# Attention with a gated quantised FFN on 8 cores: one-row float32 bias matmuls, another order of the first passes, the FFN and the end

## The chip, the cores and the metric

The kernel runs on one Trainium2 chip on 8 cores. Each core takes 2 of the 16 sequences and runs the same program; no core talks to another. The metric is the device time of one execution on the slowest core, in microseconds (us).

## The reference

Each sequence has S = 256 tokens of D = 128 features. `xn` is the layer norm of `x` without scale or shift. The result is `x + s * g`.

```python
qkv = einsum('bsi,oi->bso', xn, w_qkv) + b_qkv        # 16 heads of 8 features
q, k = rope(q), rope(k)
scores = einsum('bhqd,bhkd->bhqk', q, k) / sqrt(8)     # causal mask
attn = exp(scores - rowmax) / (rowsum + 1e-8)
s = einsum('bsi,oi->bso', attn @ v, w_out) + b_out
Wq = clip(round(W / (mean(abs(W)) + 1e-5)), -1, 1)     # for W1 and W2
h = relu(xn @ Wq1.T + b1)                              # 512 wide
g = silu(h @ Wq2.T + b2)
return x + s * g
```

## The kernel before

Everything of a core stays in SBUF. A core has NB = 2 batches (sequences) of T = 2 tiles of 128 tokens. There is no scheduler: each of the blocks `sync` (SP), `tensor` (PE), `vector` (DVE), `scalar` (ACT) and `gpsimd` (POOL) is a queue written out by hand, each queue runs strictly in its order, and semaphores (`wait_ge`) tie them together. What sets the order is therefore the text of each block, with a table of step numbers at the head of the file (`VALUES_STEP`, `HIDDEN_STEP`, `FORWARD_STEP`, `LAG`, ...).

**Front.** SP loads x (two tiles), `pack0` (q and k weights), then `pack1` (W1 and W2) and `pack2` (the rest). PE runs `keep_warm` matmuls (L309) whose result nobody reads, spreads the rope tables (L527), transposes xn (L316), projects q and k of batch 0 (`project`, L329). DVE turns them (L651 to L658) and splits them into a high and a low f16 part (L664, with ACT's L836). PE's `stack` (L337, L339) repeats them through selection matrices into `qk_stack`. DVE sums the absolute weights of W1 and W2 (L676), PE adds these sums over partitions (L549), DVE makes thresholds (L684 to L687) and quantises (L691, L696).

**Units and steps.** The scores of a core are 24 units: NG = 4 groups (a batch's half of the heads) of NU = 6 units. For each unit a *first pass* (L365, and a mask added by L366) makes a bank of scores whose row maximum DVE takes (L709); after 6 units DVE splits the maxima (`shift`, L716, L718), PE transposes them (L375), and ACT writes them as extra rows of `placed` (`place_shift`, L827, twice per group). The *second pass* (L416) makes the scores again, transposed and with the maximum already subtracted; ACT takes the exponential (L875), POOL zeroes the part above the diagonal (`causal`, L1024), and PE weighs the values (`weigh`, L437, twice per group). Step i of the loop runs the first pass of unit i and the second pass of unit i - LAG (LAG = 8), so 8 units are left over for a hand-written end after step 23. The first units of a batch read `qk_stack` with 32 rows; the others wait for 4 DMAs per batch that SP issues (`place_stacks`, L291).

**FFN.** In steps 3 to 6 PE makes the four blocks of the hidden layer (`hidden`, L503, two f16 parts), ACT writes relu twice, as f16 and as float32 (`relu`, L852, L853), and POOL subtracts (`low_h`, L1015) between its `causal` calls 1 to 4. In steps 16 to 19 PE runs `feed_forward` (L519), ahead of which one matmul adds the bias b2 (L515). The bias rows are split by POOL into three bf16 rows (`split_biases`, L971 to L986), which a full matmul with ones adds. ACT takes tanh (L913), DVE makes the gate (L791).

**End.** Per group: `weighted_copy` (L745 or L881), `heads_to_tokens` (L464), `normalise_heads` (L754, L757); per batch: `heads_to_features` (L470), `features_copy` (L749 or L885), `out_project` (L478 for the bias, L481), `gate` (L767, L770), and a DMA of 128 KB. Batch 0 goes through this before the last `weigh`, batch 1 as a whole at the end.

## Time and profile before

| | |
|---|---|
| runs | 64.76 us median of 3 (64.69 to 64.84) |
| the profiled execution | 64.72 us, span of its slowest core 63.0 us |
| spans of the 8 cores | 61.8 to 63.0 us |
| SP issues `pack0` | at 1.80 us; batch 0's projection starts at 7.24 us |
| busy | PE 51.7 us, ACT 39.2, DVE 38.4, POOL 36.6 |

The profile page is that of core 0. The span runs from the first to the last instruction; 1.7 us of the time lie around it. Busy shares are averages over stages; a busy PE includes matmuls that only keep it busy (L309). A matmul's row shows the start, and a duration with some 0.17 us until its result is there, so the distance between starts is what one costs in a queue. DMA-issuing instructions are not counted as busy.

### The profile page before, as it was taken

The numbers are of one execution on the slowest core, as the hardware profiler recorded it, in microseconds if no ns is written. First come the engines' busy times: TensorE is split into PE (matmuls) and PEld (weight loads), VectorE is DVE, ScalarE is ACT, GpSimd is POOL, SyncE is SP. The second block draws the span as 40 slices with busy tenths as digits, with TensorE's granted clock in tenths as the row PEclk, the third lists the DMA queues.
The fourth block names the chain that finished last, engine by engine and source line by source line (L and its number), as shares of the span: only waits on it lengthen the run. The fifth ranks groups of instructions, "written<-read, shape, count | busy, mean of one in ns | idle before, by whom it ended". The sixth has DMA issues, their size and how long they took to land.

```text
span 63.0 us, 1224 instructions; the slowest of 8 cores (61.8 to 63.0 us)
## 1 busy us (share of the span) xinstructions
PE 51.7 (82%) x444; PEld 30.0 (48%) x444; DVE 38.4 (61%) x88; ACT 39.2 (62%) x70; POOL 36.6 (58%) x75
## 2 busy tenths in 40 slices
PE   1999997879999984397879999999598597998600
PEld 0322674555574342285435685775463354644300
DVE  3766279697975677064699467457897213474340
ACT  0812768764245999999879673499996867500000
POOL 5847479906696349898999997011744636600000
PEclk9999999999999999999999999999999999999995
DMA  0782754900770000000059000000000000011002
GB/s 0 178 113 74 241 168 107 215 12 0 155 178 10 0 5 0 0 0 5 5 122 208 3 0 10 0 0 0 0 10 0 0 0 0 0 53 30 0 0 83
DMA packets 2396, 3.13 MB, mean 50 GB/s; under 512 B 317, under 2 KB 1494, under 8 KB 2390
## 3 DMA queue, kind: packets, MB, share of 16 engines
q1 hardware_dynamic: 2354, 3.02, 20.6%
q8 instruction: 3, 0.05, 0.3%
q10 hardware_dynamic: 36, 0.03, 0.3%
q14 instruction: 3, 0.02, 0.1%
HBM read 1.74 MB, written 0.26 MB: 32 GB/s over the span
## 4 chain that ended last, share of the span: by engine, by line
PE 48%; ACT 24%; DVE 19%; issue 3%; DVEq 0%; ACTq 0%
PE misc L309 8%; ACT placed L827 6%; PE pv L437 6%; ACT probs L875 5%; PE scores_q L365 5%; ACT hT_hi L852 4%; ACT hT L853 4%; PE scores_q L366 4%; PE scores_k L416 4%; DVE mneg L709 3%; DVE turned_lo L664 2%; PE scores_k L309 2%; PE tail L464 2%; DVE wabs L676 2%; PE scores_q L329 2%
## 5 line engine op out<-in xcount | busy, mean ns | idle before, releaser
L709 DVE TENSOR_REDUCE mneg<-scores_q 128x2 f32<-128x512 f32 (+1 forms) x24 | 16.3, 688 | 9.8 <-PE scores_q L366 9.8
L1024 POOL TENSOR_SCALAR_AFFINE_SELECT probs<-probs 128x256 f32<-128x256 f32 (+1 forms) x24 | 11.8, 503 | 9.5 <-ACT probs L875 9.2
L875 ACT ACTIVATE probs<-scores_k 128x512 f32<-128x512 f32 x22 | 12.6, 600 | 4.3 <-PE scores_k L416 4.0
L416 PE MATMUL scores_k<-placed 128*128 128x256 f16 (+1 forms) x58 | 8.5, 248 | 2.0 <-ACT placed L827 1.9
L309 PE MATMUL misc<-warm 128*128 128x512 bf16 x21 | 8.5, 506 | 1.3 <-DVE warm L622 1.3
L366 PE MATMUL scores_q<-mask_bf,ident_bf 128*128 128x256 bf16 (+1 forms) x24 | 7.5, 312 | 0.0
L827 ACT COPY placed<-misc 32x1024 f16<-32x1024 f16 x7 | 7.0, 1003 | 0.2
L416 PEld LDWEIGHTS scores_k<-placed 128*128 128x128 f16 x58 | 4.5, 98 | 4.6 <-ACT placed L827 2.4
L437 PE MATMUL pv<-probs,vaug 128*32 128x256 f32 (+1 forms) x112 | 6.0, 332 | 0.0
L365 PE MATMUL scores_q<-qk_stack,placed 128*128 128x256 f16 (+1 forms) x40 | 5.7, 246 | 0.0
L1015 POOL TENSOR_TENSOR hT_lo<-hT,hT_hi 128x512 f16<-128x512 f32 x4 | 4.6, 1156 | 0.0
L943 POOL MEMSET placed<- 128x512 f32 x8 | 3.8, 525 | 1.2 <-DVE xn L641 1.2
L309 PEld LDWEIGHTS misc<-warm 128*128 128x128 bf16 x21 | 2.4, 122 | 3.9 <-issue 2.6
L437 PEld LDWEIGHTS pv<-probs,vaug 128*32 128x32 f32 x112 | 2.9, 109 | 2.6 <-issue 0.6
L365 PEld LDWEIGHTS scores_q<-qk_stack,placed 128*128 128x128 f16 x40 | 3.2, 98 | 1.1 <-issue 0.3
L365 PE MATMUL scores_q<-qk_stack 32*128 32x256 f16 (+1 forms) x24 | 3.5, 245 | 0.2 <-ACT qk_stack L844 0.2
L1000 POOL TENSOR_TENSOR turn_a<-qk_biased,tables 128x256 f32<-128x256 f32 x2 | 1.8, 920 | 2.7 <-ACT qk_biased L866 2.7
L366 PEld LDWEIGHTS scores_q<-mask_bf,ident_bf 128*128 128x128 bf16 x24 | 2.3, 97 | 1.7 <-issue 1.3
L866 ACT ACTIVATE qk_biased<-pv,pack 128x256 f32<-128x256 f32 x4 | 1.7, 474 | 2.0 <-PE pv L329 2.0
L464 PE MATMUL tail<-ident,oT 128*128 128x128 f32 x8 | 1.7, 297 | 1.3 <-ACT oT L881 0.6
L1009 POOL TENSOR_TENSOR turned_lo<-turned,turned_hi 128x256 f16<-128x256 f32 x2 | 1.3, 670 | 2.3 <-ACT turned_hi L836 2.3
L309 PE MATMUL scores_k<-warm 128*128 128x512 bf16 x7 | 2.7, 379 | 0.0
(138 smaller groups left out, 104.9 us busy)
## 6 DMA issues: line engine op xcount, KB each, us to landing
placed<-qk_stack SPq DMA_DIRECT2D x8, 128.0 KB, 2.4
pack<-pack_in SPq DMA_DIRECT2D x1, 512.0 KB, 4.2
placed<-pattern_in SPq DMA_DIRECT2D x4, 128.0 KB, 2.6
pack<-pack_in SPq DMA_DIRECT2D x1, 258.0 KB, 3.9
xs<-x SPq DMA_DIRECT2D x2, 128.0 KB, 3.1
y<-res SPq DMA_DIRECT2D x2, 128.0 KB, 1.9
pack<-pack_in SPq DMA_DIRECT2D x1, 131.0 KB, 4.1
rope_rows<-rope_in ACTq DMA_DIRECT2D x1, 30.0 KB
```

The lines of the kernel that those rows point to most:

```text
L309: nc.tensor.matmul(bank, warm[:, 0:bank.shape[0]], warm[:, :], start=True, stop=True)
L365: nc.tensor.matmul(blocks[:, i, keys], q[:, g, queries], k[:, g, keys], start=i == 0, stop=False)
L366: nc.tensor.matmul(blocks[:, :, queries], ident_bf[:, :], mask_bf[:, :].unsqueeze(1).broadcast_to([P, heads, P]), start=False, stop=True). ...
L416: mm = nc.tensor.matmul(keys_bank(unit)[:, wide * i:wide * (i + 1)], k[:, g, keys], q[:, g, queries], start=True, stop=True)
L437: mm = nc.tensor.matmul(bank[QUAD * g:QUAD * (g + 1), P * tile:S], values_of(T * b + tile, h, jp), p, start=tile == 0 and jp == 0, stop=ti ...
L464: mm = nc.tensor.transpose(tail[:, P * i:P * (i + 1)], oT[:, n, P * i:P * (i + 1)], ident)
L709: nc.vector.tensor_reduce(dst, src, axis=AX_X, op=ALU.max, negate=True).then_inc(max_ready, 1)
L827: nc.scalar.copy(placed[other:other + QUAD, b, jp, m, :, :], misc[own:own + QUAD, :].bitcast(F16)[:, 0:S].unsqueeze(1).broadcast_to([QUAD, ...
L875: nc.scalar.activation(probs[:, n, u // 3, KINDS[u % 3], :], keys_bank(unit), ACT.Exp, scale=SCALE).then_inc(exp_ready, 1)
L943: pool.memset(placed[:, b, jp, m, :, :].rearrange("p g s -> p (g s)").bitcast(F32), 0.0).then_inc(placed_cleared, 1)
L1015: pool.tensor_tensor(hT_lo[:, f, :], hT[:, f, :], hT_hi[:, f, :], ALU.subtract).then_inc(h_lo_ready, 1)
L1024: nc.gpsimd.affine_select(out=view, in_=view, pattern=[[0, heads], [1, P]], compare_op=ALU.is_ge, fill=0.0, base=0, channel_multiplier=-1) ...
```

## The change

It does the following, all in hand-written queue order:

- W1 and W2 come as separate packs; W1's is issued behind `pack0` without a wait. Each has its own sum, gamma matmul and thresholds: W1's before step 0, W2's at steps 5 (sum), 7 (thresholds), 9 and 10 (compare, quantise).
- Both standard deviations are taken ahead of the copies of batch 0; batch 1's first projection runs between the two stacks of batch 0. POOL's `low_x` waits for DVE's two low parts.
- `hidden` runs at steps 2, 3, 4 and 6, all in `second_bank`; the relu of block 1 goes to DVE. Values move to step 5. `feed_forward` moves from step 16 to 13, the gate from step 21 to 19.
- One of the two `place_shift` copies of a group goes from ACT to DVE.
- The second passes of units 13 to 17 run in steps 21 to 23 (before: 13 to 15); `weigh` runs one step earlier.
- Biases are one-row float32 matmuls (`ones[0:1]` by `bias_rows`); POOL's splitting is gone.
- Units 22 and 23 get their causal mask from PE instead of POOL; the last batch is finished per tile of 128 queries, with two output DMAs of 64 KB, the second from ACT's queue.
- Of the 28 keep-warm matmuls (L309) 17 stay: 2 fewer ahead of step 0, 2 fewer beside the first passes, all 4 beside the second passes gone, 3 fewer at the end.

```diff
-HIDDEN_STEP = 3
-HIGH_STEPS = (3, 4)
-BELOW_STEPS = (1, 9)
-QUANTISE_STEPS = (1, 12)
-FORWARD_STEP = 16
-GATE_STEP = 19
-WARM_BESIDE_FIRST = {0: 1, 1: 1, 2: 1, 3: 1, 4: 1, 5: 1}
-WARM_BESIDE_SECOND = {4: 1, 5: 1, 6: 1, 7: 1}
-WARM_UPS = 9
+MASKED_BY_PE = 22
+SECOND_AT = {**{step: (step - LAG,) for step in range(LAG, 21)}, 21: (13, 14), 22: (15, 16), 23: (17,)}
+HIDDEN_AT = {2: 0, 3: 1, 4: 2, 6: 3}
+HIGH_STEPS = (2, 4)
+FORWARD_STEP = 13
+GATE_STEP = 17
+WARM_BESIDE_FIRST = {0: 1, 2: 1, 3: 1, 8: 1}
+WARM_UPS = 8
...
             sp.dma_start(packs[0][:], pack0_in).then_inc(pack_loaded[0], 16)
+            sp.dma_start(packs[QUANT1][:], pack1_in).then_inc(pack_loaded[QUANT1], 16)
             sp.wait_ge(x_loaded[1], 16)
...
-                keep_warm(WARM_BESIDE_SECOND.get(unit, 0), keys_bank(unit))
...
+                if masked:
+                    mm = nc.tensor.matmul(keys_bank(unit).rearrange("p (h q) -> p h q", h=heads)[:, :, 0:P], mask_bf[:, :],
+                                          ident_bf[:, :].unsqueeze(1).broadcast_to([P, heads, P]), start=False, stop=True)
...
+            def add_last_sums(u):
+                n, b, unit = NG - 1, NB - 1, NU * (NG - 1) + u
+                if unit < MASKED_BY_PE:
+                    pe.wait_ge(causal_ready, unit + 1)
+                else:
+                    pe.wait_ge(exp_ready, unit + 1)
+                for i in range(2):
+                    mm = nc.tensor.matmul(pv[QUAD * (2 * (u - 3) + i):QUAD * (2 * (u - 3) + i + 1), 1, 0:S],
+                                          values_of(T * b, head_of(3, 2 * (u - 3) + i), 1),
+                                          probs[:, n, 1, u - 3, S * i:S * (i + 1)], start=False, stop=True)
...
+            def add_last_unit():
+                pe.wait_ge(exp_ready, LAST)
+                for g in range(G):
+                    mm = nc.tensor.matmul(pv[:, 0, SLOT * (2 * g + 1):SLOT * (2 * g + 2)],
+                                          probs[:, NG - 1, 1, 2, P * g:P * (g + 1)],
+                                          vaug[:, NT - 1, 2 * head_of(3, g) + 1, :], start=False, stop=g == G - 1)
...
+            def open_last_projection():
+                pe.wait_ge(exp_ready, LAST - 2)
+                for i in range(T):
+                    nc.tensor.matmul(first_bank[:, i, 0:P], ones[0:1, :], bias_rows[:, D:2 * D], start=True, stop=False)
+            def last_to_features(i):
+                pe.wait_ge(onorm_ready, NG + i)
+                nc.tensor.transpose((misc[:, 0:P], pv[:, 1, 0:P])[i], onorm[:, 1, i, :], ident).then_inc(onT_ps, 1)
+            def last_projection(i):
+                pe.wait_ge(onT_ready, 2 + i)
+                nc.tensor.matmul(first_bank[:, i, 0:P], onT[:, 1, P * i:P * (i + 1)], wout, start=False, stop=True
+                                 ).then_inc(proj_ps, 1)
...
-                    nc.tensor.matmul(tail[:, :], ones_bf[:, :], bias_parts[:, 0:1, :].broadcast_to([P, NT, D]),
+                    nc.tensor.matmul(tail[:, :], ones[0:1, :], bias_rows[:, 0:D].unsqueeze(1).broadcast_to([1, NT, D]),
                                      start=True, stop=False)
...
             transpose_x(1)
-            project(1, (0,))
...
             stack(0, 0, 1, second_bank[:, 0, :])
-            keep_warm(1)
+            keep_warm(1, spare)
+            project(1, (0,))
...
-            def split_biases():
...
             clear_vaug()
+            pool.wait_ge(lo_by_dve, 2)
             low_x(0)
...
-            split_biases()
-            for unit in range(LAST):
+            for unit in range(MASKED_BY_PE):
                 causal(unit)
                 if 1 <= unit < 1 + FB:
                     low_h(unit - 1)
```

**ACT ahead of the first exponential.** This is ACT's queue between the biases of the second batch and the first exponentials (`hT_hi`, `hT` are the two relu outputs, `placed` the maxima's copy, `vaug` the values). Before:

```order
L895 COPY vaug<-tail 128x4x16x8
L852 ACTIVATE hT_hi<-scores_k,pack 128x512
L853 ACTIVATE hT<-scores_k,pack 128x512
L836 CAST turned_hi<-turned 128x256
L852 ACTIVATE hT_hi<-scores_k,pack 128x512
L853 ACTIVATE hT<-scores_k,pack 128x512
L836 CAST turned_hi<-turned 128x256
L852 ACTIVATE hT_hi<-pv,pack 128x512
L853 ACTIVATE hT<-pv,pack 128x512
L852 ACTIVATE hT_hi<-pv,pack 128x512
L853 ACTIVATE hT<-pv,pack 128x512
L827 COPY placed<-misc 32x1024 x2
```

The same place after the change:

```order
L962 ACTIVATE hT_hi<-scores_k,pack 128x512
L963 ACTIVATE hT<-scores_k,pack 128x512
L946 CAST turned_hi<-turned 128x256
L962 ACTIVATE hT_hi<-scores_k,pack 128x512
L963 ACTIVATE hT<-scores_k,pack 128x512
L946 CAST turned_hi<-turned 128x256
L1005 COPY vaug<-tail 128x4x16x8
L962 ACTIVATE hT_hi<-scores_k,pack 128x512
L963 ACTIVATE hT<-scores_k,pack 128x512
L940 COPY placed<-misc 32x1024
```

One relu block (two instructions) and one copy into `placed` have left ACT for DVE.

**PE where the feed-forward begins.** `pv<-probs,vaug` is `weigh`, `tail<-w2q` the feed-forward. Before, at step 16, with a first and a second pass in front:

```order
L365 MATMUL scores_q<-qk_stack,placed 128x256 x2
L366 MATMUL scores_q<-mask_bf,ident_bf 128x2x128
L416 MATMUL scores_k<-placed 128x128 x4
L515 MATMUL tail<-bias_parts,ones_bf 128x512
L519 MATMUL tail<-w2q,hT_hi 128x128
L519 MATMUL tail<-w2q,hT_lo 128x128
```

After the change, at step 13:

```order
L374 MATMUL scores_q<-qk_stack 128x256 x2
L375 MATMUL scores_q<-mask_bf,ident_bf 128x2x128
L430 MATMUL scores_k<-placed 128x128 x4
L454 MATMUL pv<-probs,vaug 32x256 x4
L454 MATMUL pv<-probs,vaug 32x128 x4
L569 MATMUL tail<-bias_rows,ones 128x512
L573 MATMUL tail<-w2q,hT_hi 128x128
L573 MATMUL tail<-w2q,hT_lo 128x128
```

The bias matmul and the feed-forward stand three steps earlier, directly behind the first `weigh`.

**The end of PE's queue.** Before, from the first half of the last `weigh` (its weighted sums go to `pv`) to the last projection:

```order
L437 MATMUL pv<-probs,vaug 32x256 x4
L437 MATMUL pv<-probs,vaug 32x128 x4
L464 MATMUL tail<-ident,oT 128x128 x2
L450 MATMUL pv<-probs,vaug 32x256 x4
L450 MATMUL pv<-probs,vaug 32x128 x4
L309 MATMUL misc<-warm 128x512 x2
L464 MATMUL tail<-ident,oT 128x128 x2
L309 MATMUL misc<-warm 128x512 x2
L470 MATMUL tail<-ident,onorm 128x128 x2
L309 MATMUL misc<-warm 128x512
L478 MATMUL tail<-bias_parts,ones_bf 128x256
L481 MATMUL tail<-pack,onT 128x128 x2
```

After the change, from the transposes of batch 0 behind that half (`misc<-ident,onorm` first) on:

```order
L507 MATMUL misc<-ident,onorm 128x128 x2
L501 MATMUL tail<-ident,oT 128x128 x2
L467 MATMUL pv<-probs,vaug 32x256 x4
L526 MATMUL scores_q<-bias_rows,ones 128x128 x2
L515 MATMUL scores_k<-bias_rows,ones 128x256
L518 MATMUL scores_k<-pack,onT 128x128 x2
L478 MATMUL tail<-ident,oT 128x128
L478 MATMUL pv<-ident,oT 128x128
L487 MATMUL pv<-vaug,probs 128x16 x4
L318 MATMUL scores_k<-warm 128x512
L531 MATMUL misc<-ident,onorm 128x128
L318 MATMUL scores_k<-warm 128x512
```

Batch 0's transposes and projection, which stood ahead of that half, now stand behind it; the last unit's values are added after the transposes to tokens instead of before, and the two halves of the last batch go separately.

## Rows read from the trace of the kernel before

**Rows 1.** The page's busy line: busy us, share of the span, instructions

```profile
PE 51.7 (82%) x444; PEld 30.0 (48%) x444; DVE 38.4 (61%) x88; ACT 39.2 (62%) x70; POOL 36.6 (58%) x75
```

**Rows 2.** PE in order of time: start us, us, name, shapes, count [idle before]

```profile
11.24 0.27 PE L337 MATMUL tail<-turned_hi,select 128*128 128x256 f16 x1 [0.19 <-DVE turned_lo L664]
12.90 0.27 PE L337 MATMUL scores_k<-turned_hi,select 128*128 128x256 f16 x1 [0.41 <-DVE turned_lo L664]
14.38 0.39 PE L365 MATMUL scores_q<-qk_stack 32*128 32x256 f16 x2
14.70 0.28 PE L366 MATMUL scores_q<-mask_bf,ident_bf 128*128 128x256 bf16 x1
15.78 1.03 PE L329 MATMUL pv<-xnT,pack 128*128 128x256 f32 x4
...
17.51 1.05 PE L490 MATMUL tail<-pack,xnT 128*128 128x128 f32 x8
...
22.06 0.38 PE L365 MATMUL scores_q<-qk_stack,placed 128*128 128x256 f16 x2
22.28 0.27 PE L366 MATMUL scores_q<-mask_bf,ident_bf 128*128 128x256 bf16 x1
36.73 0.39 PE L515 MATMUL tail<-bias_parts,ones_bf 128*128 128x512 bf16 x1
```

**Rows 3.** The chain that ended last, front: start us, us, what

```profile
1.26 4.02 PE misc L309 x9
...
11.86 0.90 DVE turned_lo L664
12.76 1.20 DVE wabs L676 x2
```

**Rows 4.** The same chain, middle: ACT from its first relu to its first exponentials

```profile
19.84 0.69 ACT hT_hi L852
20.53 0.58 ACT hT L853
21.11 0.29 ACT turned_hi L836
...
26.24 1.00 ACT placed L827
...
27.27 1.09 ACT probs L875 x2
```

**Rows 5.** PE by stretch: busy, granted clock, DMA share, GB/s

```profile
24.40:26.30 1.90, 0.03 (x1) 1.00 0.00 0
...
61.00:63.00 2.00, 0.00 (x0) 0.62 0.22 66
```

**Rows 6.** The same chain, end: last weigh to last result

```profile
54.30 0.79 PE pv L437 x16
...
60.21 0.42 DVE res L770
```

**Rows 7.** POOL in order of time: low_x, the first causal, the first behind low_h

```profile
10.90 1.57 POOL L992 TENSOR_TENSOR xnT_lo<-xnT,xnT_hi 128x256 f16<-128x256 f32 x2
...
29.64 0.77 POOL L1024 TENSOR_SCALAR_AFFINE_SELECT probs<-probs 128x256 f32<-128x256 f32 x2
36.63 1.94 POOL L1024 TENSOR_SCALAR_AFFINE_SELECT probs<-probs 128x512 f32<-128x512 f32 x4
```

**Rows 8.** DVE in order of time: copies and small operations

```profile
10.57 0.42 DVE L664 TENSOR_TENSOR turned_lo<-turned,turned_hi 128x256 f16<-128x256 f32 x1
...
48.26 0.69 DVE L738 COPY placed<-misc 32x1024 f16<-32x1024 f16 x1 [0.38 <-PE misc L385]
```

**Rows 9.** DMA issues: KB each, us to landing

```profile
pack<-pack_in SPq DMA_DIRECT2D x1, 258.0 KB, 3.9
```

**Rows 10.** Chain of waits: one feed-forward block of eight matmuls, behind its bias

```profile
37.12 0.45 PE tail L519 x8
```

**Rows 11.** Weight loads of the last projections, grouped by form

```profile
L481 PEld LDWEIGHTS tail<-pack,onT 128*128 128x128 f32 x8 | 1.1, 192 | 0.0
```

More of the change, by code:

```diff
@@ L72, in attention_ffn_gate @@
     columns = widths(S, 4 * D)
-    F = columns[WEIGHTS]["w1"]
+    F = columns[QUANT1]["w1"]
     FB = F // P
@@ L95, in attention_ffn_gate @@
         packs = [sb(f"pack{n}", [P, sum(c.values())]) for n, c in enumerate(columns)]
-        first, weights, late = [named(tile, c) for tile, c in zip(packs, columns)]
+        first, quant1, quant2, late = [named(tile, c) for tile, c in zip(packs, columns)]
         wqk, bqk = first["wqk"].rearrange("p (w d) -> p w d", d=D), first["bqk"]
-        w1, w2 = weights["w1"], weights["w2"]
+        w1, w2 = quant1["w1"], quant2["w2"]
         b1, wout, wv, bv, sum_eps = [late[n] for n in ("b1", "wout", "wv", "bv", "sum_eps")]
@@ L546, in _ @@
             stack(0, 1, 1, first_bank[:, 1, :])
-            pe.wait_ge(ones_made, 1)
-            pe.wait_ge(abs_ready, 2)
-            nc.tensor.matmul(misc[:, 0:2], ones[:, :], wabs[:, :], start=True, stop=True).then_inc(gamma_ps, 1)
+            gamma(0)
             pe.wait_ge(casts_made, 2)
@@ L771, in gate @@
                                   ALU.add).then_inc(res_ready, 1)
+            turn(0)
+            add_turns(0)
+            turn(1)
+            low(0)
+            add_turns(1)
+            low(1)
+            absolute(0)
+            stack_copy(0, 1, first_bank[:, 1, :])
+            thresholds(0)
             for step in range(LAST):
@@ L775, in _ @@
                 if step == 0:
-                    thresholds()
+                    compare(0)
+                    quantise(0)
+                if HIDDEN_AT.get(step) == 1:
+                    dve.wait_ge(pack_loaded[LATE], 16)
+                    relu(1)
+                if step == GAMMA_STEP:
+                    thresholds(1)
                 for n in range(NG):
@@ L881, in weighted_copy @@
                 nc.scalar.activation(oT[:, n, :], pv[:, n % 2, 0:S], ACT.Identity, bias=sum_eps).then_inc(oT_ready, 1)
-            def features_copy(b):
-                act.wait_ge(onT_ps, b + 1)
-                nc.scalar.activation(onT[:, b, :], tail[:, 0:S], ACT.Identity, bias=bv).then_inc(onT_ready, 1)
             for step in range(1, LAST):
-                if HIDDEN_STEP <= step < HIDDEN_STEP + FB:
-                    relu(step - HIDDEN_STEP)
-                if LAG <= step:
-                    exponential(step - LAG)
+                if HIDDEN_AT.get(step) in (0, 2, 3):
+                    relu(HIDDEN_AT[step])
+                if step == LAST - 2:
+                    place_shift(NG - 1, 0)
+                for unit in SECOND_AT.get(step, ()):
+                    exponential(unit)
                 if step == VALUES_COPY_STEP:
@@ L913, in _ @@
                     nc.scalar.activation(th[:, :], tail[:, :], ACT.Tanh, scale=0.5).then_inc(tanh_ready, 1)
-            exponential(16)
-            exponential(17)
-            weighted_copy(1)
-            for unit in range(18, 22):
+            for unit in range(18, LAST):
                 exponential(unit)
-            features_copy(0)
-            exponential(22)
-            exponential(23)
+            for i in range(T):
+                act.wait_ge(onT_ps, 2 + i)
+                nc.scalar.activation(onT[:, 1, P * i:P * (i + 1)], (misc[:, 0:P], pv[:, 1, 0:P])[i], ACT.Identity, bias=bv
+                                     ).then_inc(onT_ready, 1)
+            act.wait_ge(res_ready, 3)
+            act.dma_start(out.rearrange("b (i p) d -> b p i d", p=P)[1][:, 1, :], res[:, 1, P:S]).then_inc(late_stored, 16)
+            act.wait_ge(late_stored, 16)
         @block.gpsimd
```

317 lines of the change are left out of this document (173 added, 144 removed).

## The prediction

> **What bounds the kernel now.** I read four views in this order. The page's head: the span is 63.0 us, and no engine is busy throughout; PE has the most, 51.7 us [rows 1]. So the end is set by a chain that changes engines, and the chain of waits has to be read by stretch. In it four stretches follow one another.
>
> Front, to the first unit at 14.38 [rows 2]: PE's keep-warm matmuls, nine in 4.02 us, hold up the transposes behind them; later DVE's second `turned_lo` takes 0.90 and the two weight sums 1.20 [rows 3].
>
> Middle, to the first exponential at 27.27: ACT is on the chain without a gap from its first relu at 19.84, through eight relu passes of some 0.58, start to start, two casts of 0.29, and two copies into `placed` of 1.00 each [rows 4]. Everything behind waits for it: PE did 0.03 us between 24.40 and 26.30 [rows 5].
>
> Steady part, to the first half of the last `weigh` at 54.30 [rows 6]: PE is the nearest to full, but ACT, DVE and POOL take turns. POOL lies close to it: from its first `causal` at 29.64 to the one behind the last `low_h` at 36.63 it works without a pause [rows 7], and the feed-forward, which needs all `low_h`, begins at 36.73 [rows 2].
>
> End, 54.30 to the last result at 60.63 [rows 6]; then the output DMA to 63.0.
>
> **The change, stretch by stretch.** Costs of operations are distances between starts.
>
> Front. One keep-warm fewer ahead of the rope matmul is worth 0.45 (4.02 / 9 [rows 3]): the transposes, and all of the turn behind them, come 0.45 earlier. The other one fewer is hidden, as `project` waits for ACT's copy. ACT makes batch 1's copy behind the first cast instead of ahead of it, some 0.3 more, so the first stack begins at about 10.45 instead of 11.24 [rows 2]. POOL's `low_x` (1.57) began at 10.90 [rows 7], and DVE's low part took 0.42 just before that and 0.90 in its shadow [rows 3, 8]; with the added wait I take 0.42. That makes the low part ready at 11.55, but PE is now behind: four pairs 0.87, one keep-warm 0.22, and the moved projection 0.86 (1.03 less 0.17 [rows 2]) put the second stack at 12.4 against 12.90 [rows 2], -0.5. The second weight sum (0.60 [rows 3]) no longer lies ahead of the gamma matmul: -0.25 more. **Unit 0 at 13.65, -0.75.** The earlier W1 transfer of 256 KB is hidden unless it slows `pack0`, which landed 3.9 us behind its issue [rows 9] at 1.80, so at 5.7; the projection now wants it at about 6.8 (7.24 - 0.45), 1.0 later.
>
> Middle. PE does unit 0, a keep-warm, unit 1, the projection (0.86), unit 2, a keep-warm and then hidden block 0; the values' 0.89 (1.05 less 0.17 [rows 2]) and unit 3 are no longer ahead of it. DVE has W1 quantised at 16.35, before PE asks at 16.8. So the first relu runs at 17.4, not 19.84. From there ACT has three relu blocks of 1.15, two casts of 0.29, the values' copy of 0.5 and one `placed` copy of 1.00: 5.5, and now it waits for PE: about 0.75 for hidden block 2 (step 4) and 0.25 for block 3 (step 6, behind the values). It is free at 24.05. DVE takes relu block 1 in two operations (estimate 1.15, as ACT's), the second weight sum 0.60 and its `placed` copy 0.69 [rows 8], ready at 23.2, hidden behind ACT. **First exponential at 24.05: -2.45, and -3.2 in all.**
>
> Steady part. POOL's splitting of the biases is gone, so `causal` 0 starts when exponential 0 is done, at 24.8. The stretch of five `causal` and four `low_h` is the same 7.0 us (36.63 - 29.64 [rows 7]), so the last low part is there at 31.85. But the feed-forward now stands at step 13, which PE reaches at about 31.1: PE waits 0.75, with the second passes of units 6 and on queued behind it, hence ACT too. The bias matmul: no row shows one row of float32. Lower bound 0.22 (L515's 0.39 less 0.17 [rows 2]); upper bound: float32 costs 0.86 for 2 x 256 columns [rows 2], and narrow matmuls cost more around them: a pair with 32 rows takes 0.32 to the next start, with 128 rows 0.22 [rows 2], so 0.1 at each change of height, 1.05 in all. I take 0.95, nearest to the float32 row. Then 31.85 to the last `weigh`'s first half: bias 0.95, feed-forward 1.8, first passes 14 to 23 3.95, second passes 6 to 23 with two masks 4.3, five `weigh` of 0.79 3.95, five small transposes 1.25; 16.2 us of PE, and where I lay ACT's and DVE's work beside it step by step, 2.1 of waits (mostly steps 21 to 23, where two second passes per step wait for exponentials, and ACT's `placed` copy of the last group stands ahead of two of them). That gives 50.15, 26.1 us behind the first exponential against 27.0 before (54.30 - 27.27). **-0.9, and -4.15 in all at that point.** The pieces: a first pass of two heads 0.33 (0.22 to its mask's start, 0.11 for the mask [rows 2]), of four 0.44, the batch's last one on 32 rows 0.65; a second pass 0.22; a feed-forward block 0.45 [rows 10].
>
> The Trainium skill, "TensorEngine Tiling (Array Packing)", Key Properties, says that changing the tiling mode drains TensorE. It speaks against one-row biases; if a drain is the 0.17 of a result's way, four changes cost 0.7 instead of 0.4. The trace's 0.1 per change decides.
>
> End. Before, from 54.30: 6.3 us. Now PE has behind 50.15: `weigh` 0.79, batch 0's transposes 0.24, group 2's 0.24, the last sums 0.65 (between 0.43, all four side by side, and 0.86), two opening biases 0.45, batch 0's bias 0.43 and projection 0.45, two changes of height 0.2, the two float32 products to tokens 0.43, and the last unit: eight weight loads, between 0.13 each (four overlapped in 0.5) and 0.19 each [rows 11] without overlap, so 1.0 to 1.5; I take 1.0. That is 4.9: 55.0. DVE then: reciprocal and product 0.5 (gate 0 lies ahead but is done), PE transpose 0.3, ACT copy 0.4, projection 0.4, two gates of two 0.3 operations with the first tile's just ahead: 57.6. So the end takes 7.4: **+1.1**, as batch 0's projection moved behind the last second pass. POOL's 0.4 and one long DVE, PE round trip go, and are in this count. The output DMA I leave at 2.4.
>
> Sum: -0.75 - 2.45 - 0.9 + 1.1 = -3.0 (60.63 to 57.6), against the profiled 64.72 (0.04 below the median of 64.76): **61.7 us**.
>
> **Rivals.**
> (a) *The middle's lead is spent in the steady part.* If POOL's stretch runs past 7.0, or PE waits again where DVE (one more operation per group) is late, the lead of 3.2 is given back by another 1.0 to 1.8. For: the waits of 2.1 are my laying out, not a row. Against: PE and ACT both have less to do. Time 62.5 to 63.4, at 62.9.
> (b) *No stall at step 13, shorter end.* Cheap biases (0.22, and 0.1 each at the end) save 0.7 + 0.7, or the waits of steps 21 to 23 vanish: 60.2 to 60.9, at 60.6.
> (c) *The clock falls.* 11 of 28 keep-warms go. The granted clock stayed at 1.00 (2.4 GHz) through the 1.9 us gap at 24.40 and is 0.62 in 61 to 63, after the last matmul [rows 5]. If it falls to 1.2 GHz where PE is the bound, behind PE's wait at step 13, each us there loses 0.5; it takes more than 6 us at the lower level to eat 3.0, and 8 us of it give 61.7 + 4.0 = 65.7, slower than before. The gaps I expect are 1 us, below the one that did no harm. The Trainium skill, "TensorE: Matmul & The Clock Gate", HAM oscillation, has the clock re-throttled by idle gaps; by that rule this is the case that turns the sign.
> (d) *The change doesn't do what it says:* W1's transfer slows `pack0` or x by over 1.0, the front's 0.75 is lost and the relu waits on: 62.4 to 64.9.
>
> **How the numbers follow.** A measurement of this kernel can tell about 0.2% (0.13 us). Forecast 0.60 (61.0 to 62.5), (a) 0.18, (b) 0.10, (c) 0.05, (d) 0.04, and 0.03 for something else. Slower takes (c) and a part of (d) and the rest: 0.07; within 0.2% 0.02; faster 0.91. The range leaves out (c), most of (d), and the outer ends of (a) and (b): 60.3 to 63.1.
>
> **What would show it.** Unit 0's first pass near 13.65; the second `turned_lo` near 0.42; first relu near 17.4; first exponential near 24.05; PE idle in front of the bias matmul at about 31 to 32 with POOL's `low_h` as releaser; the bias matmul's cost to the next start (0.95); the half `weigh` at 50.15; the granted clock at 1.00 throughout; last result at 57.6. It is wrong if the first exponential comes later than 25.5, if the stretch from there to the half `weigh` takes over 27.5, or if the end takes under 6.4.

## The result and the profile after

The changed kernel takes **71.02 us**, the median of 4 runs (70.19 to 74.68), against 64.80 us (64.69 to 65.58) of the kernel before in the same session: **slower, ratio 1.081 [1.067, 1.095]**. The ratio leaves out executions in which the cores of one die ran slower than those of the other, so it lies below that of the medians; the profiled one is among those left out, but the run of 70.19 us, which is not, has nearly the same mean granted clocks (0.912 to 0.970). The forecast was 61.7 us with a range of 60.3 to 63.1, so direction and size are wrong. The profiled execution took 70.4 us; its cores differ more than before (spans 65.0 to 68.7 us, mean granted clock 0.963 to 0.911). I read core 6, which has the shortest span, for the order of events and core 2, the slowest, for the clock.

The head of the page of the kernel after (core 2), busy line and granted clock in 40 slices of the span:

```profile
PE 57.7 (84%) x441; PEld 35.0 (51%) x444; DVE 43.8 (64%) x100; ACT 35.7 (52%) x66; POOL 32.2 (47%) x65
...
PEclk9999999999999999999955555599999999999999
```

Against [rows 1] PE is 6.0 us busier with 3 instructions fewer, DVE 5.4 us busier with 12 more, ACT and POOL less. More busy time with fewer instructions says that PE's got longer, and the second line says why: six slices, 34 to 45 us, at half clock. For DVE the rows below show which got longer.

**Middle.** DVE of the kernel after, core 6, in order of time (start us, us, what); then POOL of the same stretch, and ACT's first exponential:

```profile
20.66 1.27 DVE L783 TENSOR_REDUCE mneg<-scores_q 128x2 f32<-128x512 f32 x2
21.97 2.49 DVE L790 TENSOR_SCALAR mparts<-mneg 128x16 f16<-128x16 f32 x1
24.50 0.18 DVE L792 SCALAR_TENSOR_TENSOR mparts<-mparts,mneg 128x16 f16<-128x16 f16 x1
24.59 0.68 DVE L740 TENSOR_REDUCE wabs<-pack 128x1 f32<-128x512 f32 x1
25.19 0.68 DVE L783 TENSOR_REDUCE mneg<-scores_q 128x2 f32<-128x512 f32 x1
25.90 0.68 DVE L812 COPY placed<-misc 32x1024 f16<-32x1024 f16 x1
```

```profile
21.91 0.67 POOL L1096 TENSOR_TENSOR turned_lo<-turned,turned_hi 128x256 f16<-128x256 f32 x1 [1.45 <-ACT turned_hi L946]
22.52 1.92 POOL L1051 MEMSET placed<- 128x512 f32 x4
28.06 0.41 POOL L1111 TENSOR_SCALAR_AFFINE_SELECT probs<-probs 128x256 f32<-128x256 f32 x1 [3.62 <-ACT probs L987]
```

```profile
27.39 0.60 ACT L987 ACTIVATE probs<-scores_k 128x512 f32<-128x512 f32 x1 [1.25 <-PE scores_k L430]
```

The copy of 16 maxima per partition (L790) takes 2.49 us. It starts in POOL's `turned_lo` and ends at 24.46, POOL's four memsets at 24.44. In the kernel before the same copy took 0.17. It ran at 22.34, where POOL was idle between its two `turned_lo`, with the memsets still to come (core 0, DVE and POOL):

```profile
22.34 0.17 DVE L716 TENSOR_SCALAR mparts<-mneg 128x16 f16<-128x16 f32 x1
```

```profile
21.55 0.67 POOL L1009 TENSOR_TENSOR turned_lo<-turned,turned_hi 128x256 f16<-128x256 f32 x1 [1.54 <-ACT turned_hi L836]
23.01 0.67 POOL L1009 TENSOR_TENSOR turned_lo<-turned,turned_hi 128x256 f16<-128x256 f32 x1 [0.79 <-ACT turned_hi L836]
23.62 1.92 POOL L943 MEMSET placed<- 128x512 f32 x4
```

Behind the long copy stand the weight sum, a row maximum and the `placed` copy, done at 26.58 where the forecast had it ready at 23.2. ACT's own copy ended at 26.13, so DVE is now last, not ACT.

**Steady part.** PE of the kernel after, core 6: the last maxima's transposes ahead of step 13, the bias matmul and the first half of the last `weigh`:

```profile
33.83 0.30 PE L384 MATMUL misc<-ident_h,mparts 128*64 128x128 f16 x2 [0.74 <-DVE mparts L792]
...
36.40 1.12 PE L569 MATMUL tail<-bias_rows,ones 1*128 1x512 f32 x2 [0.73 <-POOL hT_lo L1102]
37.45 0.23 PE L573 MATMUL tail<-w2q,hT_hi 128*128 128x128 f16 x1
...
55.35 0.86 PE L454 MATMUL pv<-probs,vaug 128*32 128x256 f32 x16
```

The wait ahead of the bias is 0.73 and the bias costs 1.05 (36.40 to 37.45), near the 0.75 and 0.95 of the forecast. But POOL's stretch from its first `causal` (28.06) to the one behind the last `low_h` takes 8.24 us, not 7.0 [rows 7]: it waits for exponentials inside it.

```profile
29.54 0.41 POOL L1111 TENSOR_SCALAR_AFFINE_SELECT probs<-probs 128x256 f32<-128x256 f32 x1 [1.08 <-ACT probs L987]
...
31.31 0.95 POOL L1111 TENSOR_SCALAR_AFFINE_SELECT probs<-probs 128x512 f32<-128x512 f32 x1 [0.24 <-ACT probs L987]
...
36.30 0.63 POOL L1111 TENSOR_SCALAR_AFFINE_SELECT probs<-probs 128x512 f32<-128x512 f32 x1
```

**Clock.** PE by stretch in the kernel after, core 6 and then core 2 (stretch, its length, PE busy and matmuls, granted clock, DMA share, GB/s):

```profile
22.00:24.00 2.00, 0.47 (x3) 1.00 0.01 4
24.00:26.00 2.00, 0.96 (x9) 1.00 0.00 0
26.00:28.00 2.00, 2.00 (x11) 0.50 0.00 0
28.00:30.00 2.00, 2.00 (x13) 0.65 0.03 8
```

```profile
30.00:32.00 2.00, 1.83 (x17) 1.00 0.00 0
32.00:34.00 2.00, 0.83 (x7) 1.00 0.58 123
34.00:36.00 2.00, 2.00 (x23) 0.62 0.65 148
36.00:38.00 2.00, 1.95 (x6) 0.50 0.00 0
38.00:40.00 2.00, 2.00 (x14) 0.50 0.00 0
40.00:42.00 2.00, 2.00 (x15) 0.50 0.03 8
42.00:44.00 2.00, 2.00 (x16) 0.50 0.00 0
44.00:46.00 2.00, 2.00 (x33) 0.82 0.00 0
```

Two falls from 2.4 to 1.2 GHz are possible: one between 24 and 30, behind DVE's long copy, one between 34.5 and 45, around step 13. Core 6 has the first alone, core 2 the second alone, the other six both. Core 2's bias matmul, at the low level, took 2.00 us to the next start (36.15 to 38.15), core 6's 1.05. That is rival (c), to which I gave 0.05. But on core 2 the clock was down before PE came to step 13, and PE did not wait there. It had waited until 33.58, behind DVE's copy of the next group's maxima:

```profile
33.58 0.30 PE L384 MATMUL misc<-ident_h,mparts 128*64 128x128 f16 x2 [1.17 <-DVE mparts L792]
...
36.15 2.07 PE L569 MATMUL tail<-bias_rows,ones 1*128 1x512 f32 x2
```

On cores 1 and 2 the second fall begins near 34.5, before the bias matmul; on cores 0, 3 and 7 at its start; on cores 4 and 5 some 2.4 us behind its start. The copy that core 2 waited for, L790 again, took 1.01 us there and 0.73 to 0.99 on the others, beside POOL's `causal` and `low_h`; before it took 0.35, and PE's wait was 0.32 (core 0).

**Front.** PE's first projection in the kernel after, on core 6 and on core 2:

```profile
6.82 1.53 PE L338 MATMUL scores_q<-xnT,pack 128*128 128x256 f32 x6 [0.60 <-DMA pack<-pack_in]
```

```profile
6.82 1.65 PE L338 MATMUL scores_q<-xnT,pack 128*128 128x256 f32 x3
```

```profile
pack<-pack_in SPq DMA_DIRECT2D x1, 258.0 KB, 4.8
```

On this core `pack0` lands 4.8 us behind its issue (3.9 in [rows 9], on core 0), and four of the eight cores wait 0.4 to 0.7 us for it; three did before, for 0.26 to 0.45 us. On core 2 the projection does not wait but runs at half the pace (3 matmuls in 1.65 us, 6 in 1.53 on core 6). Unit 0 starts at 14.10 on core 6 (13.96 before on the same core), at 15.42 on core 2, and at 13.65 to 14.48 on the others.

### The profile page after: what moved, and what is told of

Same layout as the page of the kernel before. It is cut to its first block, busy times and chain, and to the rows that moved or that the text cites. A ratio compares the mean times of both kernels' runs of the same rounds, so it can differ in the third digit from the quotient of the medians.

```text
span 68.7 us, 1225 instructions; the slowest of 8 cores (65.0 to 68.7 us)
## 1 busy us (share of the span) xinstructions
PE 57.7 (84%) x441; PEld 35.0 (51%) x444; DVE 43.8 (64%) x100; ACT 35.7 (52%) x66; POOL 32.2 (47%) x65
## 4 chain that ended last, share of the span: by engine, by line
PE 56%; DVE 16%; POOL 9%; ACT 8%; issue 7%; POOLq 0%
PE pv L318 7%; PE pv L454 6%; PE scores_q L338 6%; PE scores_k L430 6%; PE scores_q L374 5%; ACT probs L987 5%; PE tail L573 5%; POOL hT_lo L1102 5%; POOL probs L1111 4%; DVE mneg L783 4%; PE scores_q L375 4%; PE tail L569 3%; DVE mparts L790 3%; PE pv L338 3%; ACT placed L940 1%
## 5 line engine op out<-in xcount | busy, mean ns | idle before, releaser
L1111 POOL TENSOR_SCALAR_AFFINE_SELECT probs<-probs 128x256 f32<-128x256 f32 (+1 forms) x22 | 11.2, 512 | 17.5 <-ACT probs L987 17.0
L430 PE MATMUL scores_k<-placed 128*128 128x256 f16 (+1 forms) x58 | 9.2, 265 | 0.8 <-ACT probs L987 0.4
L454 PE MATMUL pv<-probs,vaug 128*32 128x256 f32 (+1 forms) x112 | 6.8, 364 | 0.0
L318 PE MATMUL pv<-warm 128*128 128x512 bf16 x11 | 5.2, 606 | 1.3 <-DVE warm L693 1.3
L940 ACT COPY placed<-misc 32x1024 f16<-32x1024 f16 x4 | 4.0, 1002 | 2.0 <-PE misc L384 1.3
L338 PE MATMUL scores_q<-xnT,pack 128*128 128x256 f32 x8 | 3.8, 654 | 0.0
L384 PE MATMUL misc<-ident_h,mparts 128*64 128x128 f16 x6 | 0.9, 226 | 3.2 <-DVE mparts L792 3.2
L790 DVE TENSOR_SCALAR mparts<-mneg 128x16 f16<-128x16 f32 (+1 forms) x5 | 3.4, 687 | 0.2
L573 PE MATMUL tail<-w2q,hT_lo 128*128 128x128 f16 x16 | 3.4, 290 | 0.0
L573 PE MATMUL tail<-w2q,hT_hi 128*128 128x128 f16 x16 | 3.4, 289 | 0.0
L812 DVE COPY placed<-misc 32x1024 f16<-32x1024 f16 x4 | 2.7, 687 | 0.9 <-PE misc L394 0.8
```

The costliest lines, as they stand in the source:

```text
L318: nc.tensor.matmul(bank, warm[:, 0:bank.shape[0]], warm[:, :], start=True, stop=True)
L338: mm = nc.tensor.matmul(qk_bank(b, side)[:, S * swapped:S * (swapped + 1)], wqk[:, 2 * side + swapped, :], xnT[:, b, :], start=True, stop= ...
L430: mm = nc.tensor.matmul(keys_bank(unit)[:, wide * i:wide * (i + 1)], k[:, g, keys], q[:, g, queries], start=i == 0 or not masked, stop=not ...
L454: mm = nc.tensor.matmul(bank[QUAD * g:QUAD * (g + 1), P * tile:S], values_of(T * b + tile, h, jp), p, start=tile == 0 and jp == 0, stop=ti ...
L573: mm = nc.tensor.matmul(tail[:, P * t:P * (t + 1)], part[:, f, P * t:P * (t + 1)], w2q[:, P * f:P * (f + 1)], start=False, stop=t == NT - ...
L790: dve.tensor_scalar(coarse, neg, 1.0 / SHIFT_UNITS[0], None, ALU.mult).then_inc(shift_step, 1)
```

## The experiments

The theory after this profile had three parts. **A**: the collision of DVE's copy with POOL's memsets makes the first exponential 2.2 us late. **B**: PE's queue, thinner by 11 keep-warms and with a wait at step 13, lets the clock fall. **C**: W1's transfer behind `pack0` spoils the front. The rivals were that one of the parts explains all, or that the memset only happened to be there.

**e1_clear_early.** The changed kernel, POOL's second clearing moved into the front:

```diff
             clear_vaug()
+            clear_placed(1)
             pool.wait_ge(lo_by_dve, 2)
...
             low(0)
             low(1)
-            clear_placed(1)
```

> The changed kernel with one POOL step moved: the four memsets of batch 1's part of placed (1.9 us) run right behind the memsets of vaug, at about 11 us where POOL otherwise idles, instead of at about 22 to 24 us. Theory A (these memsets hold DVE's small copy of the maxima, L790, which took 2.49 us on seven of eight cores against 0.17 before): L790 falls to under 0.6, the first exponential from about 27.3 to about 25.2, PE's idle gap in front of the first transposes of maxima goes, and with it the clock's first fall; 66 to 68 us instead of 70.2. Theory B (DVE's delay has another source, such as its own longer queue): L790 stays over 1.5 and the time stays at 70. Theory C (only the missing keep-warms matter): the first exponential may move, but the granted clock still falls near 25 and near 36, and the time stays over 69.

67.63 us (67.45 to 68.84), ratio 1.039 [1.031, 1.047]: 3.4 us back by moving four memsets. Core 6, DVE, ACT and PE:

```profile
22.00 0.63 DVE L790 TENSOR_SCALAR mparts<-mneg 128x16 f16<-128x16 f32 x1
```

```profile
25.23 0.60 ACT L987 ACTIVATE probs<-scores_k 128x512 f32<-128x512 f32 x1 [0.41 <-PE scores_k L430]
```

```profile
33.94 1.89 PE L569 MATMUL tail<-bias_rows,ones 1*128 1x512 f32 x2 [0.73 <-POOL hT_lo L1102]
```

The first exponential is 2.16 us earlier on core 6 and the first fall is gone everywhere. The second stays on all cores, 3.4 or 6.8 us long, somewhere between 32.5 and 41.5.

**e4_before_clear_mid.** The mirror: the kernel before with its memsets moved between POOL's two `turned_lo`, so that they meet DVE's copy there too.

```diff
             low(0)
+            clear_placed(1)
             low(1)
-            clear_placed(1)
```

> The kernel before, with POOL's memsets of batch 1's part of placed moved between its two turned_lo operations, so that they run at about 22.2 to 24.1 us, over DVE's copy of the maxima at 22.34. Theory A: that copy takes 1.5 to 2 us instead of 0.17, hidden block 3 behind it on PE comes later and the first exponential moves from 27.3 to 28.5 or so; time 65.5 to 66.5. Theory B (no contention between the two): the copy stays at 0.17 and the time within 0.5 us of the kernel before.

67.25 us (67.10 to 67.44), ratio 1.034 [1.026, 1.042], more than the 65.5 to 66.5 expected. DVE and POOL on core 7:

```profile
21.91 1.76 DVE L716 TENSOR_SCALAR mparts<-mneg 128x16 f16<-128x16 f32 x1
```

```profile
21.72 1.92 POOL L943 MEMSET placed<- 128x512 f32 x4
```

On five cores the copy again ends with the memsets (23.67 and 23.64 here), and the first exponential comes at 28.1 to 29.0 instead of 26.2 to 27.3. On the other three it took 0.83 us, and the first exponential stands at 26.7 to 27.1. Four of the five cores with the long copy also lost the clock from about 25 to 32, which is the part that I had not expected. So the collision needs nothing else of the change.

**e2_fill.** The changed kernel with 20 keep-warm matmuls put into PE's queue (the expectation says 22; the diff has 16 and 4), and a wait of PE at step 7 for the values, whose bank they then use.

```diff
+                if step == 7:
+                    pe.wait_ge(v_ready, 1)
+                FILL = {4: 1, 5: 1, 6: 6, 7: 1, 9: 1, 10: 1, 11: 1, 12: 4}
+                keep_warm(FILL.get(step, 0), misc[:, :] if step < 7 else tail[:, :])
...
+                keep_warm(4 if step == FORWARD_STEP else 0, tail[:, :])
```

> The changed kernel with 22 keep-warm matmuls put in: 1 each at steps 4, 5, 7, 9, 10 and 11, 6 at step 6 in front of the transposes of the maxima, 4 at step 12, 4 in front of the feed-forward's bias, most of them where PE would only wait. Theory A (DVE held by POOL's memsets is the first cause): L790 still takes about 2.5, the first exponential stays at about 27.3. Theory C (the clock's falls are the larger cost, and PE's idle gaps let it fall): the granted clock stays at 1.00 up to the end, the stretch from the first exponential to the last one's end falls from about 31 to about 28.5, and the time to 66 to 67 us. If the clock falls although PE is kept busy, theory C is wrong about the gaps and the time stays at 70.

67.62 us (66.31 to 70.75), four runs, too scattered for an interval. The profiled execution is the one of 70.75 us. The clock is 1.00 on all cores to the end, with the copy of the maxima still at 1.56 to 2.50 us and the first exponential at 25.7 to 28.4, and at 31.5 on core 3. Core 3 has a span of 69.0 where the others have 63.2 to 65.9: its first projection waits 1.16 us for `pack` and then runs at half pace (3.75 us), as does core 2's. So what this execution has over the others is the front's. PE by stretch on core 6:

```profile
24.00:26.00 2.00, 1.30 (x11) 1.00 0.00 0
26.00:28.00 2.00, 1.79 (x14) 1.00 0.00 0
```

So what fills PE's queue decides the clock. Its price is in the spans: in the changed kernel the time from unit 0 to the end is 50.9 us on core 6 (3.4 us low), 52.3 on cores 4 and 5 (6.8 us low) and 53.1 to 54.2 on the five others (10.2 us low), so 0.3 to 0.5 us for each us at the low level. With the clock whole, the first to the end of the last exponential still takes 28.6 us (27.15 before, core 0): there the steady part itself is longer.

**e8_before_less_warm.** The kernel before without its keep-warms beside the steps:

```diff
-WARM_BESIDE_FIRST = {0: 1, 1: 1, 2: 1, 3: 1, 4: 1, 5: 1}
-WARM_BESIDE_SECOND = {4: 1, 5: 1, 6: 1, 7: 1}
+WARM_BESIDE_FIRST = {0: 1, 2: 1, 3: 1}
+WARM_BESIDE_SECOND = {}
```

> The kernel before, with only the keep-warms beside its steps cut as in the change (3 of 6 beside first passes, all 4 beside second passes; the 12 ahead of step 0 and the 5 at the end stay). Theory C1 (the thinner PE work alone lets the clock fall): a fall between 24 and 36 us on most cores, time 66 to 68. Theory C2 (the falls need the longer idle gaps that the DVE copy and the wait for the low parts bring): the clock stays at 1.00, the time within 0.5 us of the kernel before.

65.10 us (64.94 to 65.22), ratio 1.003 [0.9995, 1.006]. On six of eight cores the clock is low for 3.4 us between 25 and 30.5; cores 4 and 5 keep it. PE's long gap, on core 0 of this kernel and on its core 4, then on core 0 of the kernel before; and PE by stretch on core 0 of this kernel:

```profile
25.53 0.39 PE L416 MATMUL scores_k<-placed 128*128 128x256 f16 x2 [2.11 <-ACT placed L827]
```

```profile
25.58 0.39 PE L416 MATMUL scores_k<-placed 128*128 128x256 f16 x2 [2.11 <-ACT placed L827]
```

```profile
26.27 0.39 PE L416 MATMUL scores_k<-placed 128*128 128x256 f16 x2 [1.89 <-ACT placed L827]
```

```profile
24.00:26.00 2.00, 0.47 (x5) 0.99 0.00 0
26.00:28.00 2.00, 2.00 (x12) 0.50 0.00 0
```

The keep-warms taken out leave PE with less work ahead of the gap, and the gap is 0.2 us longer. With the same gap of 2.11 core 0 loses the clock and core 4 keeps it. So removing keep-warms alone brings a fall, and this weakens my argument that a 1.9 us gap had done no harm [rows 5]: all eight cores kept the clock with it, and six of eight lost it with 0.2 us more and thinner work. Which of the two did it is not separated. The fall costs little there: from the first exponential to the end of the last one it takes 27.8 to 27.9 us on the six cores with it and 27.1 on the other two, and the kernel's time differs by some 0.3 us, within its interval. That ACT, as the bound, hides the rest is likely but not shown.

**e3_forward16.** The changed kernel with the feed-forward back at step 16 and the gate at 19 (`FORWARD_STEP = 16`, `GATE_STEP = 19`).

> The changed kernel with the feed-forward at steps 16 to 19 and the gate at step 21, as before the change. Theory D (PE's wait of 0.7 us for the low parts at step 13 and the bias matmul behind it bring on the second fall of the clock at 36 to 44): no fall in that stretch, first fall near 25 unchanged, time 67 to 68.5. Theory C (thinner PE work from step 6 on, not this wait): the clock falls in the stretch from 34 to 44 all the same, the time stays within 1 us of 70.

67.30 us (66.69 to 67.92), ratio 1.032 [1.022, 1.042]. Each core has one fall (3.4 us between 25 and 31, or 34 to 38.5 on two), none has one at 38.5 to 45. So the wait for POOL at step 13, with the one-row matmul behind it, makes the second fall longer or brings it on, but on two cores it comes without them.

**e5_front.** The front alone mended: W1's transfer behind x's last tile and the two keep-warms back.

```diff
-WARM_UPS = 8
+WARM_UPS = 9
...
-            sp.dma_start(packs[QUANT1][:], pack1_in).then_inc(pack_loaded[QUANT1], 16)
             sp.wait_ge(x_loaded[1], 16)
+            sp.dma_start(packs[QUANT1][:], pack1_in).then_inc(pack_loaded[QUANT1], 16)
...
-            keep_warm(1, spare)
+            keep_warm(2, spare)
```

> The changed kernel with W1's transfer issued behind the wait for x again, as before the change, and with the one keep-warm ahead of the rope matmul and the one ahead of the first projection put back. Theory E (W1's transfer, issued right behind pack0, delays pack0, PE waits for it ahead of the first projection, and in one core of eight the clock is then still at 1.2 GHz in the projection): no core waits for pack0 any more, no core has a first projection of 3.8 us, unit 0 stands between 13.3 and 14.0 on every core. As the two later losses (the copy of 2.5 us, the clock's falls) are still there, the time stays within 69 to 70.5. If theory E is wrong, unit 0 stays spread up to 15.4.

70.66 us (70.50 to 70.75). No core waits for `pack`, none has the projection at half pace, unit 0 starts at 13.93 to 14.56, later than the 13.3 to 14.0 expected; the falls are there as in the changed kernel (four cores have both, three the second, one the first). By itself part C is worth no more than the scatter. `pack0` lands no earlier with W1's transfer moved back (4.1 to 5.0 us behind its issue, 3.9 to 5.1 in the change): what hides it is that PE asks later.

**e6_clear_fill_front.** Parts A, B and C mended together: the edits of e1, e2 (with 2 keep-warms instead of 6 in step 6) and e5.

> The changed kernel with all three mended: POOL's memsets of batch 1 at 11 us, 18 keep-warms put back (2 at step 6, 4 each at steps 12 and 13, 8 at others), W1's transfer and the front's keep-warms as before the change. If contention, clock and front are all that is wrong with the forecast, the granted clock is 1.00 to the end, the first exponential stands at 25.1, the stretch behind it takes the 28.6 us that it took with the clock held, the end 6.9, so the last result at 60.6: 64.6 us, no difference from the kernel before. The forecast's 26.9 for the steady part would give 62.9.

64.90 us (64.72 to 64.99), ratio 1.001 [0.998, 1.004]: no difference from the kernel before. The loss against it is accounted for, and what remains is the change without collision and at clock 1.00: it gains nothing. Core 0: exponential, bias, half `weigh`:

```profile
25.17 0.60 ACT L992 ACTIVATE probs<-scores_k 128x512 f32<-128x512 f32 x1
```

```profile
34.04 1.12 PE L569 MATMUL tail<-bias_rows,ones 1*128 1x512 f32 x2
...
52.99 0.86 PE L454 MATMUL pv<-probs,vaug 128*32 128x256 f32 x16
```

**e10_clear_fill.** Parts A and B mended, the front as the change has it.

> The changed kernel with POOL's clearing early and the keep-warms put in, its front left as the change has it: against e6_clear_fill_front (64.9) this prices the front, W1's transfer behind pack0 and the keep-warms taken out there. Theory (W1's transfer delays pack0 and so the first projection on some cores): some cores wait 0.4 to 1.2 us for pack at the first projection and start unit 0 0.3 to 1.5 us later than in e6, the slowest core is 0.3 to 1.0 us longer, time 65.2 to 65.9. Rival (the front as changed costs nothing, its waits are made up later): 64.7 to 65.0.

65.90 us (65.17 to 69.26), ratio 1.012 [1.007, 1.017], above e6's: part C costs some 0.7 us once nothing else hides it. The profiled execution is one of the shortest (65.19): cores 2, 3 and 6 wait 1.3, 0.8 and 0.8 us for `pack`, but no core's projection starts later than 7.25, as in e6, so it does not show where the time went. In the run of 69.26 us one core has a span of 67.3 at a granted clock of 0.985 and the others 62.6 to 63.3, the picture of e2's core 3; that its front ran at half pace is likely but not shown. Nor is it separated whether W1's transfer or the keep-warms taken out of the front are the cause.

**e7_clear_fill_front_fwd16.** e6 with the feed-forward at 16 and the gate at 19, and without e2's four keep-warms ahead of the feed-forward.

> The same three mended, and the feed-forward back at steps 16 to 19 with the gate at 21. Theory F (the steady part lost 1.7 us against the forecast because PE stands at step 13 in front of the low parts, which POOL's stretch of 8.3 us delivers late): without that wait the stretch from the first to the last exponential takes 27.0 to 27.5, last result at 59.2 to 59.5, 63.2 to 63.6 us, faster than both kernels. If the stretch is PE's work and not that wait, it stays at 28.3 or more and the time at 64.5.

64.08 us (63.94 to 64.20), ratio 0.988 [0.983, 0.992]: faster than both kernels, though by less than expected (63.2 to 63.6). From the first exponential to the end of the last one it takes 27.6 us instead of 28.6; some 0.2 of that can be the four keep-warms.

**e9_e7_end.** e7 with the end in another order, without two keep-warms:

```diff
             open_last_projection()
-            out_project(0)
             last_heads_to_tokens()
             add_last_unit()
-            keep_warm(1, second_bank[:, 1, :])
             last_to_features(0)
-            keep_warm(1, second_bank[:, 1, :])
+            out_project(0)
             last_to_features(1)
...
             normalise_last(0)
-            gate(0)
             normalise_last(1)
+            gate(0)
```

> The kernel of e7_clear_fill_front_fwd16 (64.08 us, ratio 0.988) with the end put in another order: TensorE does the last head's transposes, the last unit's add and the features of query tile 0 ahead of the output projection of tile 0, two keep-warm groups gone; VectorE takes gate(0) behind the last normalisation. Theory (the end is bound by TensorE's queue, where out_project(0) stands ahead of the last transposes): the last transposes start about 1.0 us earlier, the end from half weigh to the last result goes from about 6.85 to 6.3 us, time about 63.6. Rival (the end is bound by the chain normalise, transposes, projection, layer norm of the last tile): the end stays at 6.85 and the time within 0.2 of 64.08.

64.43 us (64.16 to 71.02), ratio 0.992 [0.989, 0.995]: no gain. The last transposes do start 0.9 earlier, but `gate(0)` now stands between the last normalisation and the last gates on DVE (core 4):

```profile
58.19 0.42 DVE L844 SCALAR_TENSOR_TENSOR sg<-scores_k,gate 128x256 f32<-128x256 f32 x1 [0.95 <-PE scores_k L518]
...
58.99 0.28 DVE L904 SCALAR_TENSOR_TENSOR sg<-scores_q,gate 128x128 f32<-128x128 f32 x1
```

and the last result is 6.84 us behind the last exponential's end, as in e7 (6.85). Cores 0 and 3 also show the clock low from about 58 on, ahead of the last projections, where every core of e7, with its two keep-warms, stayed at 1.00 to 59.5.

**e11_e9_fwd15.** e9 with the feed-forward at step 15 and the gate at 18.

> e9_e7_end with the feed-forward block of step 15 and its gate one step earlier (FORWARD 15, GATE 18). Theory (with step 13 the wait stood in the steady part, with 16 it doesn't; 15 is near 16): within 0.3 us of e9. Rival (any earlier step lets the block's waits stand in TensorE's queue): 0.4 to 0.9 us longer than e9, with a wait of over 0.3 us at the feed-forward's bias matmul.

64.02 us (63.88 to 64.25), ratio 0.985 [0.981, 0.990], 0.4 us below e9 where no more than 0.3 either way was expected; the rival, that an earlier step costs time, is out.

**e12_e7_fwd15.** e7, its end kept, with the feed-forward at step 15 and the gate at 18.

> The kernel of e7_clear_fill_front_fwd16 (64.08 us, ratio 0.988; its end in the order of the change, with its keep-warms) with the feed-forward block at step 15 and the gate at 18. Theory (step 15 saves TensorE's wait of step 13 and packs the later steps 0.3 us tighter than 16, as e11 against e9 showed, and the end's keep-warms keep the clock at 1.00 where e9 and e11 lost it): 63.6 to 63.9 us, from the first exponential to the end of the last one 27.35 us against 27.63 of e7, clock 1.00 to the last result. Rival (e11's lead over e9 came from the clock at the end alone): within 0.1 us of e7's 64.08.

**63.79 us** (63.71 to 64.01), ratio 0.984 [0.979, 0.989], the fastest of all; 27.34 us from the first exponential to the end of the last one on core 0. Its interval overlaps those of e7 and e11, so a gain over e7 is likely but not shown.

## Why the prediction was wrong

The miss is 9.3 us (71.02 against 61.7). Two steps made the larger part of it: the small DVE copy of the maxima, which the sum for the middle took at its old 0.17 us, and the clock, which it took at 1.00 throughout. With either alone mended the kernel is still slower (67.6 us, e1 and e2). With both and the front mended (e6) 6.1 us come back, to no difference; the other 3.2 are terms of the sum that were too small, as large as the whole gain forecast.

**Front, -0.75: wrong.** With the front mended (e6) unit 0 starts at 13.96 on core 0, with `project` at 6.65: from `project` to the first stack 4.00 us, as before (7.24 to 11.24 [rows 2]). The 0.3 for ACT's reordered copy was no gain: DVE still turns the second half ahead of the first low part. The rest of the step held: second `turned_lo` 0.43 for 0.42, second stack 1.95 behind the first as laid out. Core 0 was the latest of the cores before (unit 0 at 13.30 to 14.38); in e6 they stand at 13.87 to 14.56, so the front gained nothing. The 0.45 for the keep-warm is not in e6, which has it back; in the change itself it is not seen either (13.65 to 14.48, and 15.42 on core 2). The slack of 1.0 us ahead of `pack0` was a reading of one core: before, `pack0` landed 3.8 to 4.9 us behind its issue, median 4.3, and three cores already waited for it; in the change 3.9 to 5.1, median 4.8. This is near rival (d), which I held to 0.04, but that W1's transfer delays `pack0` is not shown, as e5 has the same 4.1 to 5.0 without it.

**Middle, -2.45: the first step that failed.** In the change first exponential and unit 0 stand 13.3 us apart on core 6 (27.39, 14.10), against 10.4 forecast. I checked the `placed` copy of DVE (0.69) and took the small copy ahead of it at its old 0.17, without asking what POOL does at that moment, though POOL's memsets stood in the trace I read. It took 2.49, and e1 and e4 show the memsets as the cause from both sides. Mended it is 11.2 (e6): 0.3 of the remaining 0.8 lies ahead of the first relu, where DVE's two quantising steps take 0.89 and 1.09 (0.48 and 0.75 before), 0.5 behind it. (The forecast's own terms from 17.4 on add up to 23.9, not 24.05, so they missed by 0.1 more.) Mended, it is still 1.7 us better than the 12.9 before: the idea works once the collision is gone.

**Steady part, -0.9: wrong by 1.7 even at full clock.** In e6 it is 27.8 us (25.17 to 52.99) against 26.1 forecast and 27.0 before. Of the 1.7, 1.1 lie ahead of the bias matmul (8.9 instead of 7.8): the 7.0 us of POOL's stretch were measured where POOL had a backlog; with its splitting gone it starts with the first exponential and takes 7.9 in e6. Some 0.6 of the 0.9 are waits for exponentials, 0.3 are longer `causal` calls (one takes 1.09 for 0.64, while DVE quantises W2). The other 0.2 stand ahead of the bias because of the four keep-warms that e6 has there. The rest (0.65) is behind it, my laying out of 18.3 against 18.95. This is rival (a), to which I gave 0.18. Step 13 was too early: 15 or 16 gives 1.0 to 1.2 back (e7, e12).

**End, +1.1: right.** 7.6 in e6 and in the change, for 7.4. It is the one term of the sum that held.

**Clock, 1.00 throughout: the second step that failed.** Rival (c) named the mechanism and nearly the price: 8 us low for 4.0 us, against 3.4 to 10.2 us low at 0.3 to 0.5 each. Its place, behind the wait at step 13, holds for five cores at most: the first fall stands behind DVE's long copy, and on cores 1 and 2 the second began ahead of step 13, behind the wait for the maxima. Its chance of 0.05 was wrong too. I had set it by one gap that did no harm; in e8, with a gap 0.2 us longer and fewer keep-warms, six cores fall. The Trainium skill, "TensorE: Matmul & The Clock Gate", HAM oscillation, has idle gaps re-throttle the clock. The trace agrees in kind, but in e8 the same gap of 2.11 us does it on core 0 and not on core 4, so its length alone is no measure.

The sum: 3.4 us come back with A alone and some 3.4 with B alone (its runs scatter over 4.4 us), 5.1 with both (e10), 6.1 of the 6.2 with C too. The parts are not additive, since a fall near 26 is itself set off by DVE's late copy.

## What to carry to other kernels

When an instruction moves, look at what every other engine runs at its new time, not only at who waits for it: a 0.17 us copy became 2.49 and cost more than any gain of the change. Keep-warm matmuls are to be taken out last and one place at a time, reading the granted clock of each core after it, because one gap that did no harm is no proof for the next. A start or a landing time is to be read on all eight cores: here `pack0`'s differed by 1.1 us between them. A producer's stretch measured with a backlog is not its duration when it starts earlier.

## What the runs showed of the hardware

- **A small DVE copy can be held by POOL's memsets.** A float32 to f16 copy of 16 elements per partition within SBUF took 0.17 alone, 0.63 behind one `turned_lo` (e1), and 1.55 to 2.50 with four memsets running, on all eight cores of the change; row maxima from PSUM kept their pace beside the memsets (in the kernel before, two in 1.29 us from 23.98 on). The Trainium skill, "SBUF — State Buffer", Who interferes with whom, has a lock on a port pair that such copies and GpSimd share, held for the whole instruction. The trace agrees, and shows more: the loser may wait through POOL's whole back-to-back series (2.49 on seven cores) or through part of it (1.55 on core 2), with one and the same program.
- **Float32 one-row matmuls.** 512 columns in two matmuls cost 1.05 us at 2.4 GHz, 2.00 at 1.2, change of height included, against 0.22 for the one bf16 matmul of full height before.
- **The same DMA lands at different times on the cores.** `pack0` of 258 KB took 3.8 to 4.9 us in the kernel before and 3.9 to 5.1 in the change, where W1's 256 KB are issued right behind it; e5, without that, has 4.1 to 5.0. So no effect of the second transfer on the first is shown.
- **Half pace without a fall on record.** The kernel starts at half pace: the first eight keep-warms of the change take 0.45 us each on core 2 and core 6 alike (3.59 in all), later ones 0.22. Core 6 is at full pace from about 5.6 us; core 2's first projection still took 3.8 us, while the record of the granted clock shows 1.00 for both. Such a projection is seen on 4 of the 40 cores profiled with the changed front (core 2 of the change, of e1 and of e2, core 3 of e2) and on none of the 72 with W1's transfer and the front's keep-warms as before. What holds the low pace stays open.
